# A hint at the head of each engine's tile loop for its closing branch

**Profiler page.** The page is one execution under the profiler, slowest core; times in us unless marked ns, Lnnn a source line. Parts: engine busy times, 40 slices in busy tenths (PEclk is TensorE's granted clock), DMA queues, the critical chain, the costliest instruction groups (busy, mean ns, idle before and its releaser), DMA issues.

```text
span 2390.5 us, 44163 instructions
## 1 busy us (share of the span) xinstructions
PE 2217.6 (93%) x9008; PEld 1648.6 (69%) x9008; DVE 2062.8 (86%) x5494; ACT 1838.1 (77%) x6479; POOL 1004.1 (42%) x929
## 2 busy tenths in 40 slices
PE   0689999999999999999999999999999999999999
PEld 0367777777777676777777777776767777677766
DVE  1379999989989898998999899898989989999992
ACT  0368888878878787887888788788878888888884
POOL 7524444444444444344444444444444444444110
PEclk9999999999999999999999999999999999999999
DMA  3467776776777677677777767776776777677650
GB/s 87 106 144 164 165 155 153 167 162 144 162 159 159 145 165 158 142 162 163 153 153 165 164 143 163 157 163 143 164 168 145 160 160 164 141 165 161 138 108 1
DMA packets 141699, 355.13 MB, mean 149 GB/s; under 512 B 30041, under 2 KB 41217, under 8 KB 140593
## 3 DMA queue, kind: packets, MB, share of 16 engines
q0 software_dynamic: 57664, 206.71, 46.8%
q1 hardware_dynamic: 83738, 146.32, 20.3%
q10 hardware_dynamic: 72, 0.14, 0.0%
HBM read 124.88 MB, written 8.66 MB: 56 GB/s over the span
## 4 chain that ended last, share of the span: by engine, by line
PE 71%; DVE 13%; issue 8%; ACT 2%; POOL 2%; SPq 1%; DMA 1%; DVEq 1%; ACTq 0%
PE parts L920 19%; PE parts L922 18%; PE parts L921 18%; PE x_sum L884 12%; DVE lanes L805 5%; DVE p_part L681 2%; POOL rows L402 2%; ACT scaled L555 1%; DVE relu_sum L714 1%; DVE pairs L650 1%; PE turned L869 1%; DVE folded L706 1%; DMA other<-spread_from 1%; PE parts L951 1%; PE x_sum L878 1%
## 5 line engine op out<-in xcount | busy, mean ns | idle before, releaser
L920 PE MATMUL parts<-w_high,x_high 128*128 128x512 f32 (+1 forms) x2560 | 1165.5, 455 | 89.3 <-DVE lanes L805 55.8
L555 ACT ACTIVATE lanes<-parts,act_fields 128x128 f32<-128x128 f32 x3072 | 879.6, 402 | 263.0 <-PE parts L922 259.7
L805 DVE SCALAR_TENSOR_TENSOR lanes<-parts,dve_fields,lanes 128x128 f32<-128x128 f32 x3328 | 948.6, 341 | 131.3 <-PE parts L922 123.5
L921 PE MATMUL parts<-w_low,x_high 128*128 128x512 f32 (+1 forms) x2560 | 992.6, 388 | 0.0
L922 PE MATMUL parts<-w_high,x_low 128*128 128x512 f32 (+1 forms) x2560 | 992.1, 388 | 0.0
L555 ACT ACTIVATE scaled<-parts,act_fields 128x128 f32<-128x128 f32 x3072 | 845.4, 417 | 116.3 <-PE parts L922 116.3
L402 POOL DMA_INDIRECT rows<-tbl,idx x650 | 751.1, 1155 | 200.7 <-issue 199.4
L430 POOL DMA_DIRECT2D lanes<-scaled x256 | 248.1, 969 | 1106.9 <-ACT scaled L555 1080.0
L920 PEld LDWEIGHTS parts<-w_high,x_high 128*128 128x128 f32 x2560 | 482.5, 188 | 327.9 <-DVE lanes L805 113.6
L921 PEld LDWEIGHTS parts<-w_low,x_high 128*128 128x128 f32 x2560 | 483.9, 189 | 168.5 <-issue 91.4
L922 PEld LDWEIGHTS parts<-w_high,x_low 128*128 128x128 f32 x2560 | 482.0, 188 | 97.0
(11 more groups left out here) (99 smaller groups left out, 747.5 us busy)
## 6 DMA issues: line engine op xcount, KB each, us to landing
lanes<-scaled POOLq DMA_DIRECT2D x256, 768.0 KB, 7.3
other<-spread_from SPq DMA_DIRECT2D x384, 234.0 KB
one<-spread_from SPq DMA_DIRECT2D x64, 234.0 KB
rows<-tbl,idx POOLq DMA_INDIRECT x650
spread_from<-fields_t SPq DMA_DIRECT2D x64, 132.0 KB
other<-spread_from SPq DMA_DIRECT2D x64, 88.0 KB
rest<-rest SPq DMA_DIRECT2D x63, 68.0 KB
rest<-rest_low SPq DMA_DIRECT2D x63, 68.0 KB
```

Source lines behind the costliest of these rows:

```text
L555: last_one = nc.scalar.activation(into, parts[:, g % BANKS, S2 * j:S2 * (j + 1)], ACT.Copy, scale=act_fields[:, m, i:i + 1])
L805: nc.vector.scalar_tensor_tensor(out=into, in0=part, scalar=scale, in1=into if made else b2_rows[:], op0=ALU.mult, op1=ALU.add).then_inc(t ...
L920: nc.tensor.matmul(into, high, w2_high[:, w], start=True, stop=False)
L921: nc.tensor.matmul(into, high, w2_low[:, w], start=False, stop=False)
```

**Timings so far.**

| what | value |
|---|---|
| time, median of 3 | 2389.13 us |
| time of the profiled execution | 2392.41 us |
| its span | 2390.5 us |
| granted TensorE clock, mean | 0.992 |
| PE busy | 2217.6 us, 93% |
| DVE busy | 2062.8 us, 86% |
| ACT busy | 1838.1 us, 77% |
| POOL busy | 1004.1 us, 42% |
| DMA queue that fetches instructions (q14) | 210 packets, 1.72 MB |

**Reference program.**

```python
e = jnp.stack([tbl_0[ids[:, 0]], ..., tbl_38[ids[:, 38]]], axis=1)      # 2048 x 39 x 16
def _cin_layer(x0, xk, W, b):
    return jax.nn.relu(jnp.einsum('bhd,bmd,shm->bsd', xk, x0, W) + b[None, :, None])
x1 = _cin_layer(e, e, W1, b1)        # W1 128 x 39 x 39
x2 = _cin_layer(e, x1, W2, b2)       # W2 128 x 128 x 39
z = jnp.concatenate([x1.sum(axis=-1), x2.sum(axis=-1)], axis=-1)
h = jnp.concatenate([z, dense_ctx], axis=1)
h = jnp.maximum(h @ W_top1 + b_top1, 0.0)
h = jnp.maximum(h @ W_top2 + b_top2, 0.0)
y = h @ W_top3
```

**Patch.** Each of the five tile loops is opened with an option that puts one instruction at the head of every iteration. It names the loop's closing branch and where that branch goes. Nothing else changes: the trip counts are the same (15 on SyncE, 14 on the other four), and so are the bodies.

```diff
-            with sp.Fori(0, TILES - 1) as t:
+            with nc.Fori(0, TILES - 1, engines=[sp.engine], hint_back_edge=True) as t:
                 tile(t)
...
-            with pool.Fori(1, TILES - 1) as t:
+            with nc.Fori(1, TILES - 1, engines=[pool.engine], hint_back_edge=True) as t:
                 tile(t)
...
-            with act.Fori(1, TILES - 1) as t:
+            with nc.Fori(1, TILES - 1, engines=[act.engine], hint_back_edge=True) as t:
                 tile(t)
...
-            with dve.Fori(1, TILES - 1) as t:
+            with nc.Fori(1, TILES - 1, engines=[dve.engine], hint_back_edge=True) as t:
                 tile(t)
...
-            with pe.Fori(1, TILES - 1) as t:
+            with nc.Fori(1, TILES - 1, engines=[pe.engine], hint_back_edge=True) as t:
                 tile(t)
```

**Effect.** Faster: a run takes 1.0% less time than it did.

The kernel with the five hints takes 2364.2 us (median of 4, 2361.4 to 2367.5), against 2389.1 us: a ratio of 0.9898, 95% interval 0.9881 to 0.9916.

A forecast was written before the change was run, and what follows sets the result against it. TensorE (93% busy) was taken to bound the tiles, held up at heads by ScalarE. The saving lay between 20 us (TensorE's waits) and 28 us (13 jumps); 24 off 2389 gave 2365 us, range 2359 to 2375.

The forecast's parts named there:

- the one tile entered without a jump: First tile of the loop: lasts 136.85 us against 139.04 us for the twelve after it, so 2.2 us a jump.
- a sum of waits: TensorE's waits for ScalarE at 13 tile heads: 20.0 us in all, 1.5 us each; low end of the saving.
- the tiles: Looped tiles with a jump against the one without: 2.2 us a jump, 28 us for 13; high end of the saving.
- the fetch of the jump's target: At 13 tile heads, the claimed cause of idle time before the copy of the fields: 3.6 us each on ScalarE.
- a hinted jump costs nothing: At tile heads: 1.5 of ScalarE's 3.6 us are hidden by TensorE's lead, so a fraction of a microsecond should cost nothing.
- The feared way to a slower kernel: At each iteration's head: hinted fetch displaces the code coming next, 13 x 3.6 = 47 us added, 2412 us; chance of slower 0.04.
- is held up by ScalarE: At a tile's head TensorE waits for ScalarE to free a PSUM bank: 20.0 us in all, 1.5 us each.
- the lesser stall: VectorE's idle time at 13 tile heads, 27.0 us or 2.1 us each, said to go with ScalarE's.
- The engines left out: TensorE shows no gap of its own at its jump; GpSimd and SyncE have slack; no saving counted for them.

**Why the prediction was right, and where its picture was too simple.**

**The main cause.** Before the change ScalarE stood idle for 3.6 us and VectorE for 2.1 us after each of the 13 jumps back, and TensorE, which bounds the kernel, stood still in consequence. With hints on those two engines alone the idle times vanish, a tile falls from 139.03 to 136.87 us, and the kernel takes 0.9899 of the time before, the same as with all five hints (0.9898). The 2.16 us a tile make 28 us over 13 jumps; the profiled executions differ by 27.8 us over the looped tiles, the medians by 24.9 us.

**The size.** The prediction took the one tile entered without a jump (136.85 us) as the measure of what a hinted tile would last, against 139.04 us for the others, and forecast a saving of 20 to 28 us, 2365 us in all. That held: tiles last 136.87 us and the median is 2364.2 us. How close the middle of the range came is luck: 24 us was taken halfway between a sum of waits (20 us) and the tiles (28 us), the tiles gave back the whole 28, and the interval of the ratio, 0.9881 to 0.9916, allows anything from 20 to 28 us. The same code run once without the suspected cost, which the trace already held, was the better measure than the sum of TensorE's waits.

**The cause of the gap.** It was read as the fetch of the jump's target. Three things bear it out: an ordinary instruction in the hint's place left the time at 1.0009 and the gaps at 3.7 and 2.2 us; with the loops written out there are no jumps and no gaps; and the first of the two queues that fetch instructions moved 210 packets before, 199 with ScalarE's hint alone, 197 with all but ScalarE's and 185 with all five. By the Trainium skill ("Runtime: NRT & Kernel Launch", Instruction fetch mechanics) the fetch runs straight on ahead of the code and a taken branch out of its window has to wait; the traces agree with the stall, 3.6 us on ScalarE and 2.1 us on VectorE at each jump. That the hint starts this fetch early is inferred from the same runs: the stall goes with it, and about one packet less is fetched for each hinted jump of ScalarE and of VectorE.

**That a hinted jump costs nothing.** Right: 0.04 us from the last scaling to the copy, where 3.69 us stood, and no tile longer than the one entered without a jump. The feared way to a slower kernel, a stall at the head that replaces the one at the jump, did not come.

**What was wrong: whose stall it was.** The prediction said that TensorE "is held up by ScalarE" and called VectorE's "the lesser stall" that goes with it. That would make ScalarE's hint alone worth the whole. It was worth 4.6 us (0.9986): TensorE, free of ScalarE, at one head stood 1.54 us for VectorE's product of the pairs instead, and with that product moved out of the way still 0.95 us for the PSUM bank that VectorE reads. The other way round, hints on all engines but ScalarE gave 0.9994. The trace before already held this. At the head by 526 us:

```profile
528.02 0.68 DVE L650 TENSOR_TENSOR pairs<-one,other 117x512 f32<-117x512 f32 x1
...
528.26 0.50 PE L920 MATMUL parts<-w_high,x_high 128*128 128x512 f32 x1 [1.47 <-ACT lanes L555]
...
529.06 1.02 PE L884 MATMUL x_sum<-pairs,w 117*128 117x512 f32 x2
```

ScalarE lets TensorE into its next group at 528.26 us. TensorE's use of the pairs comes behind that group, at 529.06 us, and VectorE had finished them at 528.70 us, only 0.36 us earlier. So VectorE's lateness left no wait in the list here, and with ScalarE on time TensorE could gain those 0.36 us at this head before it met the pairs; the mean tile fell by 0.33 us. At the head by 1085 us, where ScalarE's gap was one of the shortest (3.09 us), TensorE even before the change waited 0.26 us for the pairs. The forecast of the time was spared because the change removed both stalls.

**The engines left out.** TensorE, GpSimd and SyncE showed no gap that mattered and were given nothing in the sum. Right: with hints on ScalarE and VectorE alone the tile is 136.87 us, the same as with all five.

**What to carry to other kernels.**

Where a loop in registers has a long body, look for idle time without a shown cause at the first instruction behind the jump, once for each jump; the iteration that is entered without one tells what the jumps cost. A wait names the engine that came last and not those that would have come next: before a stall is removed on one engine alone, look whether another is late at the same moment, and by how little its result came ahead of its use. Here one engine's fix gave 4.6 us, the others' none, and both together 25 us.

**What the runs showed of the hardware that was not expected.**

- The stall after a jump differs by engine: 3.0 to 4.0 us on ScalarE, 2.1 us of idle time (at most 2.5) on VectorE, none to be seen on TensorE, though its body is the longest (563 matmuls and as many weight loads a tile on the average, against 405 recorded instructions on ScalarE). The Trainium skill (the same page and section) gives TensorE a larger instruction memory than the others; no run here shows whether that is the reason.
- The hints of TensorE, GpSimd and SyncE changed the fetch queue's packets by one (186 without them, 185 with them), those of ScalarE and VectorE by 24.
- Straight code beat the hinted loop, 2355.6 to 2364.2 us, with 9146 executed instructions fewer, though more code was fetched for it: 2.23 against 1.77 MB over the two queues that fetch instructions, in 202 packets against 200.
